# Eight-core Perceiver block: loads paced by scores, rows of ones by memset, stacked keys of batch 1 in halves

### What does this kernel compute?

```python
x = x + xattn(layernorm(x), ctx, ctx)   # x (16,64,128), ctx (16,1601,128); 16 heads of 8
#   q, k, v = linear(...); softmax(q k / sqrt(8)) v; then Wo, bo
x = x + mamba_and_mlp(layernorm(x))     # in_proj, conv of 4 taps, silu, scan over 64 steps,
#   gated RMS norm, out_proj; then layernorm, 128 -> 512 -> 128 with gelu
x = x + moe(layernorm(x))               # 8 experts of width 342, two picked by distance,
#   silu(x Wg + bg) * (x W1 + b1), W2, b2
```

### What does the change do?

The loads behind the attention's start are issued one at a time after given counts of finished exponentials instead of in groups after row maxima. The rows of ones of all slots come from memsets on VectorE and GpSimd, which write two bf16 ones as one float32 word, instead of two DMA copies. The stacked keys of batch element 1 are copied in two halves of the keys, each after its own splits. ScalarE issues the load of the second half of context 1. `ORDER` has another sequence, with the same units in it.

```diff
--- before.py
+++ after.py
@@ -30,6 +30,8 @@
 SLOTS = BC * G
 LKP = LK + 1
 
+TWO_ONES = 1.0019378662109375
+
 
 V_BK, V_MQ, V_R = 0, 1, 2
 V_LN1W, V_LN1B, V_LN2W, V_LN2B, V_CB, V_D, V_NW, V_FCB, V_BV, V_BQ, V_BQL = 4, 5, 6, 7, 8, 11, 13, 15, 19, 20, 24
@@ -62,15 +64,15 @@
 
 
 ORDER = (
-    "K0.0 K0.1 K0.2 x0.0 K0.3 q0.0",
-    "q0.1 q0.2 K1.0 K1.1 m2 q0.3 v0.0 m2 v0.1 m4 K1.2 m2 v0.2 m1",
-    "t0.0 m2 S0.0 S0.1 m2 K1.3 m1 S0.2 S0.3 m1 v0.3 S0.4 m1 P0.0 m1 S0.5 m2",
-    "t1.0 S0.6 P0.1 m1 S0.7 S1.0 m1 S1.1 m2 P0.2 P0.3 m1 S1.2 S1.3 m2 S1.4 P1.0",
-    "t2.0 m1 S1.5 P1.1 S1.6 m1 S1.7 m2 S2.0 P1.2 P1.3 S2.1 m1 S2.2 m1 v1.0 S2.3 m1 S2.4 m1 P2.0",
-    "t3.0 m1 S2.5 S2.6 m2 S2.7 P2.1 m1 S3.0 S3.1 m1 P2.2 P2.3 m1 S3.2 S3.3 m1 v1.1 m1 S3.4 m1 S3.5",
-    "t4.0 P3.0 P3.1 S3.6 m1 S3.7 m2 S4.0 P3.2 P3.3 m1 S4.1 m1 S4.2 v1.2 v1.3 S4.3 S4.4",
-    "t5.0 S4.5 m3 P4.0 P4.1 S4.6 m1 S4.7 m1 S5.0 m2 S5.1 P4.2 P4.3 S5.2 S5.3 m2 S5.4 m1 P5.0",
-    "t6.0 S5.5 S5.6 P5.1 m1 S5.7 m1 S6.0 m2 S6.1 P5.2 P5.3 S6.2 S6.3 f0.0 S6.4 S6.5 P6.0",
+    "K0.0 K0.1 x0.0 K0.2 q0.0",
+    "q0.1 K0.3 K1.0 m1 q0.2 q0.3 K1.1 m2 v0.0 m3 K1.2 m2 K1.3 m2 v0.1 m1",
+    "t0.0 m2 S0.0 S0.1 m2 v0.2 m1 S0.2 v0.3 S0.3 m1 S0.4 m1 P0.0 m1 S0.5",
+    "t1.0 S0.6 m2 S0.7 P0.1 m1 S1.0 S1.1 m3 P0.2 P0.3 m1 S1.2 S1.3 m1 S1.4 m1 P1.0",
+    "t2.0 S1.5 m1 P1.1 m1 S1.6 S1.7 m1 S2.0 m1 P1.2 P1.3 m1 S2.1 m1 S2.2 v1.0 S2.3 m2 S2.4 P2.0 m1 S2.5",
+    "t3.0 m1 S2.6 m1 S2.7 P2.1 P2.2 P2.3 S3.0 m1 S3.1 m1 v1.1 S3.2 m1 S3.3 m1 P3.0",
+    "t4.0 m1 S3.4 S3.5 m1 v1.2 m1 S3.6 m1 S3.7 P3.1 m1 S4.0 m1 S4.1 P3.2 P3.3 S4.2 m1 v1.3 S4.3 m2 S4.4",
+    "t5.0 m1 S4.5 P4.0 P4.1 S4.6 m2 S4.7 S5.0 m2 S5.1 P4.2 P4.3 m1 S5.2 S5.3 m2 S5.4 P5.0",
+    "t6.0 S5.5 S5.6 P5.1 m2 S5.7 S6.0 m2 S6.1 P5.2 P5.3 S6.2 S6.3 f0.0 S6.4 S6.5 P6.0",
     "t7.0 S6.6 S6.7 P6.1 S7.0 S7.1 P6.2 P6.3 S7.2 S7.3 S7.4 P7.0 S7.5 i1.0 S7.6 S7.7 P7.1 P7.2 P7.3 f1.1",
 )
 
@@ -258,8 +260,9 @@
         s_ctx1 = [sem(f"s_ctx1_{half}") for half in range(2)]
         s_wgu = [sem(f"s_wgu{e}") for e in range(E)]
         s_w2 = sem("s_w2")
-        s_ones = sem("s_ones")
-        s_stack = [sem(f"s_stack{s}") for s in range(SLOTS)]
+        s_ones, s_ones_b1 = sem("s_ones"), sem("s_ones_b1")
+        s_stack = [sem(f"s_stack{s}") for s in range(G)]
+        s_stack_b1 = [sem(f"s_stack_b1_{half}") for half in range(2)]
         (s_init, s_pconst, s_wsplit, s_cthi, s_ctlo, s_ln, s_xn, s_qlow, s_khi, s_qm0, s_qm, s_qm_b1, s_rowmax,
          s_shift, s_filled, s_by_act, s_by_dve, s_score, s_exp, s_pv, s_osum, s_rden, s_bv, s_xres) = [
             sem("s_" + n) for n in "init pconst wsplit cthi ctlo ln xn qlow khi qm0 qm qm_b1 rowmax shift filled "
@@ -309,21 +312,18 @@
             to = values[0:m, b, 4 * r:4 * r + n, :].rearrange("p k (g c) -> p (k g) c", c=VW)
             return copy(to[:, :, 1:VW - 1], o[0:m, 0:P * n].rearrange("p (a c) -> p a c", c=GH * HD))
 
-        def stack(queue, s, term):
-
-            b, g = slot_of(s)
-            queue.dma_start(k_stack[term:P:STEP, b, g, 0:LK],
-                            (k_lo if term == 2 else k_hi)[g:P:G, b, :]).then_inc(s_stack[s], 16)
-
-        def stack_half(queue, half, term):
-
-            ks = slice(0, 2 * CH) if half == 0 else slice(2 * CH, LK)
-            queue.dma_start(k_stack[term:P:STEP, 0, 0, ks],
-                            (k_lo if term == 2 else k_hi)[0:P:G, 0, ks]).then_inc(s_stack0[half], 16)
-
-        def stack_batch1(queue, term):
-            queue.dma_start(k_stack[term:P:STEP, 1, :, 0:LK],
-                            (k_lo if term == 2 else k_hi)[:, 1, :]).then_inc(s_stack[G], 16)
+        def stack(queue, s, term, ks, signal):
+
+            queue.dma_start(k_stack[term:P:STEP, 0, s, ks],
+                            (k_lo if term == 2 else k_hi)[s:P:G, 0, ks]).then_inc(signal, 16)
+
+        def half_of_keys(half):
+            return slice(0, 2 * CH) if half == 0 else slice(2 * CH, LK)
+
+        def stack_batch1(queue, half, term):
+            ks = half_of_keys(half)
+            queue.dma_start(k_stack[term:P:STEP, 1, :, ks],
+                            (k_lo if term == 2 else k_hi)[:, 1, ks]).then_inc(s_stack_b1[half], 16)
 
         def masked_queries(e, b, gs):
 
@@ -335,72 +335,66 @@
 
         @block.sync
         def _(sp):
-            def shift_rows(slots):
-
-                to = k_stack[TERMS:P:STEP].rearrange("p b g k -> p (b g) k")[:, slots, :]
-                sp.dma_start(to, k_stack[TERMS:P:STEP, 0, 0, :].unsqueeze(1).to_broadcast(to.shape)).then_inc(s_ones, 16)
-
             def load_expert(e):
                 if e >= NSTAGE:
                     sp.wait_ge(s_wsp, 2 * (e - NSTAGE) + 2)
                 sp.dma_start(wgu[:, e % NSTAGE], A["wgu"][:, e]).then_inc(s_wgu[e], 16)
-
-            def load_context1(half):
-                ks = slice(0, 2 * CH) if half == 0 else slice(2 * CH, LK)
-                sp.dma_start(ctx_in[:, 1, ks], A["ctx"][:, 1, ks]).then_inc(s_ctx1[half], 16)
 
             sp.dma_start(wkey[:], A["wkey"]).then_inc(s_wk, 16)
             sp.dma_start(x[:], A["x"]).then_inc(s_x, 16)
             sp.dma_start(ctx_in[:, 0, 2 * CH:], A["ctx"][:, 0, 2 * CH:]).then_inc(s_ctx0[1], 16)
             sp.wait_ge(s_ctx0[0], 16)
             sp.dma_start(wvq[:], A["wvq"]).then_inc(s_wvq, 16)
-            load_context1(0)
+            sp.dma_start(ctx_in[:, 1, 0:2 * CH], A["ctx"][:, 1, 0:2 * CH]).then_inc(s_ctx1[0], 16)
             sp.wait_ge(s_ones0, 1)
             for half in range(2):
                 sp.wait_ge(s_khi, 2 * half + 2)
-                stack_half(sp, half, 0)
-                stack_half(sp, half, 1)
+                stack(sp, 0, 0, half_of_keys(half), s_stack0[half])
+                stack(sp, 0, 1, half_of_keys(half), s_stack0[half])
                 sp.wait_ge(s_klo, 2 * half + 2)
-                stack_half(sp, half, 2)
-            load_context1(1)
-            shift_rows(slice(1, G))
+                stack(sp, 0, 2, half_of_keys(half), s_stack0[half])
+            sp.wait_ge(s_ones, 1)
             for s in range(1, G):
                 for term in range(TERMS):
-                    stack(sp, s, term)
-            shift_rows(slice(G, SLOTS))
+                    stack(sp, s, term, slice(0, LK), s_stack[s])
             load_expert(0)
             sp.dma_start(rows[:], A["rows"].to_broadcast([P, NR])).then_inc(s_rows, 16)
+            sp.wait_ge(s_ones_b1, 1)
+            for half in range(2):
+                sp.wait_ge(s_khi_b1, 2 * half + 2)
+                stack_batch1(sp, half, 0)
+                stack_batch1(sp, half, 1)
+                sp.wait_ge(s_klo_b1, 2 * half + 2)
+                stack_batch1(sp, half, 2)
             sp.dma_start(mid[:], A["mid"]).then_inc(s_mid, 16)
-            sp.wait_ge(s_khi_b1, NCH)
-            stack_batch1(sp, 0)
-            stack_batch1(sp, 1)
-            sp.wait_ge(s_klo_b1, NCH)
-            stack_batch1(sp, 2)
+            sp.wait_ge(s_stack_b1[1], TERMS * 16)
             load_expert(1)
+
+            def at_scores(s, u):
+
+                sp.wait_ge(s_exp, HALVES * s + u)
+
+            at_scores(3, 2)
             load_expert(2)
-
-            def after_slot(n):
-
-                sp.wait_ge(s_rowmax, n + 1)
-
-            after_slot(2)
+            at_scores(3, 6)
+            sp.dma_start(win[:], A["win"]).then_inc(s_win, 16)
+            at_scores(4, 2)
+            sp.dma_start(k1_full[:, 0:TAPS * CONV], A["cw"].to_broadcast([P, TAPS * CONV])).then_inc(s_cw, 16)
+            at_scores(5, 2)
             load_expert(3)
-            sp.dma_start(win[:], A["win"]).then_inc(s_win, 16)
-            after_slot(3)
-            sp.dma_start(k1_full[:, 0:TAPS * CONV], A["cw"].to_broadcast([P, TAPS * CONV])).then_inc(s_cw, 16)
-            after_slot(4)
+            at_scores(5, 6)
+            sp.dma_start(wout[:], A["wout"]).then_inc(s_wout, 16)
+            at_scores(6, 2)
             load_expert(4)
-            sp.dma_start(wout[:], A["wout"]).then_inc(s_wout, 16)
+            at_scores(7, 0)
             load_expert(5)
-            after_slot(5)
+            at_scores(7, 7)
             load_expert(6)
             sp.dma_start(wfc[:], A["wfc"]).then_inc(s_mlp, 16)
-            after_slot(6)
             sp.dma_start(wproj[:], A["wproj"]).then_inc(s_mlp, 16)
+            load_expert(7)
             sp.dma_start(bgu[:], A["bgu"]).then_inc(s_bgu, 16)
-            load_expert(7)
             for half in range(2):
-                after_slot(6 + half)
                 es = slice(E // 2 * half, E // 2 * half + E // 2)
                 sp.dma_start(w2[:, es], A["w2"][:, es]).then_inc(s_w2, 16)
 
@@ -414,6 +408,7 @@
             pool.memset(exponents[:, 0:6], -0.5).then_inc(s_pconst, 1)
             pool.memset(exponents[:, 6:8], 0.5).then_inc(s_pconst, 1)
             pool.memset(ones_mat[:], 1.0).then_inc(s_pconst, 1)
+            pool.memset(k_stack[:, 1].bitcast(F32), TWO_ONES).then_inc(s_ones_b1, 1)
 
             def power(asked, cols):
```

(10 more changed lines are left out.)

### What did one profiled run look like?

How to read it: one execution, slowest core, us unless ns; L and a number is a source line. 1 busy time by engine, 2 the same in 40 slices (tenths; PEclk the granted TensorE clock), 3 DMA queues, 4 the chain that set the end, 5 groups by cost and what they waited for, 6 DMA issues and landing times.

```text
span 109.5 us, 3559 instructions; the slowest of 8 cores (105.0 to 109.5 us)
## 1 busy us (share of the span) xinstructions
PE 94.9 (87%) x1302; PEld 71.0 (65%) x1302; DVE 68.4 (62%) x180; ACT 63.2 (58%) x154; POOL 61.8 (56%) x93
## 2 busy tenths in 40 slices
PE   5958996999979909999999999389989898799991
PEld 4625452556747606676776767379867777689990
DVE  5328897989966814497977266342334047988781
ACT  3075852588967805799999871047252554356650
POOL 1009999959989194038547999936705942900000
PEclk9999999999999996799999999976999999999999
DMA  2966287298988986006292333000000000000000
GB/s 26 215 190 252 75 235 277 91 180 297 406 207 235 265 283 190 6 2 222 31 229 85 135 138 135 18 9 0 0 0 0 0 0 6 0 3 6 0 0 24
DMA packets 5240, 12.25 MB, mean 112 GB/s; under 512 B 834, under 2 KB 1794, under 8 KB 5224
## 3 DMA queue, kind: packets, MB, share of 16 engines
q1 hardware_dynamic: 4936, 11.49, 34.1%
q10 hardware_dynamic: 288, 0.54, 2.1%
HBM read 8.79 MB, written 0.07 MB: 81 GB/s over the span
## 4 chain that ended last, share of the span: by engine, by line
PE 46%; POOL 15%; DMA 15%; DVE 10%; issue 6%; SPq 6%; ACT 1%; DVEq 0%; POOLq 0%
DMA k_stack<-k_lo 9%; PE ps L716 6%; DMA ctx_in<-in_ctx 6%; PE ps L628 6%; PE ps L692 5%; PE ps L854 5%; PE ps L756 4%; POOL wconv L503 4%; POOL w_lo L492 3%; POOL w_hi L487 2%; PE ps L839 2%; DVE half_max L1059 2%; POOL pow_out L420 2%; PE ps L840 2%; PE ps L845 2%
## 5 line engine op out<-in xcount | busy, mean ns | idle before, releaser
L1059 DVE TENSOR_REDUCE half_max<-ps 128x1 f32<-128x401 f32 x64 | 32.9, 569 | 10.7 <-PE ps L628 10.5
L922 ACT ACTIVATE probs<-ps 128x512 f32<-128x512 f32 (+1 forms) x64 | 29.9, 519 | 4.0 <-PE ps L692 3.5
L716 PE MATMUL ps<-probs,values 128*32 128x192 f32 (+2 forms) x448 | 16.4, 271 | 3.2 <-issue 3.2
L628 PE MATMUL ps<-k_stack,q_m 64*128 64x401 bf16 x64 | 17.3, 342 | 1.2 <-DMA k_stack<-k_lo 1.1
L692 PE MATMUL ps<-q_sc,k_stack 64*128 64x128 bf16 (+1 forms) x208 | 17.2, 222 | 0.1
L716 PEld LDWEIGHTS ps<-probs,values 128*32 128x32 f32 (+1 forms) x448 | 11.0, 110 | 4.6 <-issue 1.5
L586 PE MATMUL ps<-spin 128*128 128x256 bf16 x91 | 12.9, 296 | 1.2 <-DVE spin L999 1.2
L692 PEld LDWEIGHTS ps<-q_sc,k_stack 64*128 64x128 bf16 (+1 forms) x208 | 10.4, 96 | 2.6 <-ACT probs L922 0.3
L492 POOL TENSOR_TENSOR w_lo<-wgu,w_hi 128x684 bf16<-128x684 f32 x8 | 11.9, 1482 | 0.4
L628 PEld LDWEIGHTS ps<-k_stack,q_m 64*128 64x128 bf16 x64 | 5.7, 94 | 9.7 <-issue 4.4
L586 PEld LDWEIGHTS ps<-spin 128*128 128x128 bf16 x91 | 9.5, 108 | 3.1 <-DVE spin L999 1.2
(11 more groups left out here) (195 smaller groups left out, 180.0 us busy)
## 6 DMA issues: line engine op xcount, KB each, us to landing
wgu<-in_wgu SPq DMA_DIRECT2D x8, 342.0 KB, 5.1
w<-in_w SPq DMA_DIRECT2D x2, 690.0 KB
k_stack<-k_hi SPq DMA_DIRECT2D x2, 400.2 KB, 4.7
ctx_in<-in_ctx SPq DMA_DIRECT2D x2, 399.5 KB, 5.4
k_full<-in_cw SPq DMA_DIRECT2D x1, 768.0 KB, 9.3
k_stack<-k_hi SPq DMA_DIRECT2D x6, 100.1 KB, 3.3
mid<-in_mid SPq DMA_DIRECT2D x1, 456.0 KB, 5.4
ctx_in<-in_ctx ACTq DMA_DIRECT2D x1, 401.0 KB, 5.2
```

The costliest lines, as they stand in the source:

```text
L628: last = pe.matmul(o[:, 0:CH], q_m[rows_, b, g].rearrange("p r q -> p (r q)"), keys_stack(a)[rows_, chunk(c)], start=True, stop=True)
L716: last = pe.matmul(ps[32 * group:32 * group + 32, SUMS_BANK, cols], values[0:m, b, k, VW * g + at:VW * g + at + 32], probs[0:m, n % NPROB, ...
L922: nc.scalar.activation(probs[0:m, n % NPROB, 0:k, P * p:P * p + P], ps[0:m, bank, 0:P * k].rearrange("p (k c) -> p k c", c=P), ACT.Exp, sc ...
L1059: dve.tensor_reduce(half_max[:, a % 2, p, c:c + 1], o[:, 0:CH], AX.X, ALU.max).then_inc(s_by_dve, 1)
```

### How long did it take before?

| | value |
|---|---|
| median of 3 runs | 111.95 us (111.62 to 116.42) |
| profiled execution, its own time | 111.33 us |
| its span, slowest core (core 4) | 109.5 us |
| spans of the 8 cores | 105.0 to 109.5 us |
| busy on core 4: TensorE, VectorE, ScalarE, GpSimd | 94.9, 68.4, 63.2, 61.8 us |
| DMA on core 4 | 12.25 MB, mean 112 GB/s |

### Did it help?

Change in run time: -4.2%.

The changed kernel takes 106.71 us (median of 10 runs, 105.64 to 109.13), the kernel before beside it 111.85 us. The ratio is 0.958, 95% interval 0.949 to 0.966: 4.2% faster. The ratios with an interval leave out the executions in a slower state of the cores, the medians take all of them. The profiled execution took 107.02 us, with spans of 100.7 to 105.1 us.

A forecast was written before the change was run, and what follows sets the result against it. TensorE sets the pace from about 8 to 58 us; 109.5 - 2.9 - 0.5 + 0.7 = 106.8 us of span, plus 2.4 us gives 109.2, taken as 108.9 as other cores' stalls should shrink; range 106.3 to 112.0.

The forecast's parts named there:

- The stall of 2.91 us goes with the pacing: TensorE on the slowest core, at 38.22 us: spreading the loads over counts of exponentials removes the stall, minus 2.9 us.
- TensorE's own instructions come late behind a deep queue of loads: Reading of the 2.91 us stall at 38.22 us: loads fed back to back at 38.74 delay TensorE's instructions.
- The stacks come 1.2 us earlier, of which 0.5 counts: Stacks of slot 1: ones copy and context load leave the queue ahead, 1.2 us earlier start, 0.5 us counted.
- The new memsets cost nothing: Rows of ones: three slots take about 2.1 us on VectorE, and GpSimd idles 6.99 us before its first power.
- The order was taken as neutral: New sequence of TensorE's work in the attention: the forecast sum has no term for it.
- A shorter stall of 0.7 us in the burst behind the attention: After the last slot's exponentials: experts, projections and last weights come in one burst, 0.7 us added back.
- GpSimd's backlog stays: After the attention: nothing is removed, the backlog still ends with the power at 70.39 us and simply starts earlier.

### Why was the prediction right, and where it was not?

The prediction was 108.9 us (106.3 to 112.0), faster; measured were 106.71 us. The direction held and so did the range, near its lower end; the gain was forecast at 3.0 us and came out at 5.1. In spans of the slowest core the forecast was 109.5 to 106.8 us, and the profile after has 105.1; the rest is that the median stood 2.4 us above the profiled span before and 1.6 after.

The gain has two causes of about the same size: stacked keys that come sooner, and loads that no longer stop TensorE. Stacked keys first: with the old order of work and the old issue of the weights, the rows of ones by memset, the two halves of batch 1's stack and the context load from ScalarE brought the kernel from 112.0 to 109.4 us. And TensorE no longer runs into a burst of weight loads in the middle of the attention, behind which its own instructions came late: with the loads issued as before and all else changed the kernel took 110.5 us in place of 106.7, and between 34 and 42 us TensorE stopped again on "issue", for 1.79 to 3.43 us on seven of eight cores; with the paced loads alone the kernel before fell from 112.2 to 109.8 us. Both together, in the old order, are worth 8.1 us (112.17 to 104.05). On the mean span of the eight cores the stacks are worth 4.2 us alone, the pacing 2.6 and both 7.6, so on the average core they nearly add up; on the slowest core the first alone gains less, since earlier stacks bring TensorE sooner to the burst, where it then stopped for up to 4.02 us. The third finding is a loss: the new order costs 2.7 us of this again (106.71 against 104.05, 2.0 us by the mean spans).

That the sum came out near is in part luck. The prediction had too little for the stacks and nothing for the loss through the order, and these two errors have opposite signs.

- **"The stall of 2.91 us goes with the pacing."** Right in mechanism, too small in size. On the slowest core the stop is followed by a stretch with a granted clock of 0.73 from 42 to 48 us, though TensorE is busy there all the time. The prediction counted the stop and left out the clock behind it. Undoing the pacing costs 3.8 us by the medians and 3.2 us by the mean spans. The Trainium skill, in "TensorE: Matmul & The Clock Gate", Part 1, describes this gate, with 1.2 GHz after idling and 2.4 GHz when warm. The trace agrees in that the lower clock stands behind the stop on this core; core 0 of the same profile stopped for 1.81 us at 38.5 us and kept its full clock. On three other cores the fall, at 32.8 to 33.9 us, stands behind shorter stops and waits of 0.42 to 0.84 us for stacked keys, so the lower clock is not the price of the burst alone.
- **"TensorE's own instructions come late behind a deep queue of loads."** Right for what the traces can show. The stop goes and comes with the dense loads (DMA share from 30 to 42 us: 0.85 before, 0.34 after, 0.84 with the old issue), and it ended 1.44 us after a late 16 KB packet of instructions, as 39 of the 40 stops over 0.8 us on "issue" between 20 and 60 us in all profiles ended 1.2 to 1.8 us after one. The prediction pointed at the loads issued at 38.74 us, but TensorE had stopped at 38.22 already: the loads in flight were of those issued from 27.05 to 32.20 us, three experts and two more weights, 2.1 MB in all. What holds the packet up among them is not shown.
- **"The stacks come 1.2 us earlier, of which 0.5 counts."** The step that failed most in size. The 1.2 us themselves are right (slot 1's stack issued at 12.67 us in place of 13.93), but the stack side alone is worth 2.6 us by the medians and 4.2 by the mean spans. Copying the rows of ones by DMA again costs 2.2 us, and copying batch 1's stack whole again, behind the load of `mid`, about 1.3 us. The halves were not in the sum at all, though the chain of the kernel before runs through the copy of batch 1's stack for 6.41 us from 26.31 us on (TensorE did other work meanwhile, and at the end it waited 0.40 us for the copy on this core and 0.4 to 1.1 us on six others). The prediction priced only the start of slot 1, and its 0.5 was a guess at what other work would hide.
- **"The new memsets cost nothing."** Right: 2.06 us for the three slots, 2.1 forecast, in idle time.
- **The order was taken as neutral.** Wrong: with the old order put back the kernel took 104.05 us. Most of the loss lies ahead of the first maximum, which comes 1.6 us later on the mean of the cores (19.3 against 17.7 us), and every core waits there in one of two ways. On five of eight cores of the changed kernel TensorE waits 1.9 to 2.6 us for the first stack, until 13.1 to 14.5 us. With fewer projections ahead, ScalarE issues the 400 KB of context 1 sooner, on these cores within 0.32 us of the last small copy of the stack (9.38 against 9.70 us on core 0), and this copy lands late. On the three cores where the load follows by 0.44 us there is no such wait, but these had waited 1.1 to 1.2 us shortly before for the normalised x from VectorE, which the new order asks for one projection sooner; no core waits for it with the old order. With the load moved behind the stack the wait shrinks, but 1.3 to 2.0 us of waiting for the context replace it.
- **"A shorter stall of 0.7 us in the burst behind the attention."** Right that one is left, wrong in its place: behind 58 us no matmul of any core waits more than 0.2 us for "issue", and the 1.23 us are lost inside the attention, at 48.6 us on core 0, where the load of expert 3 had been issued at 47.40. Behind the attention something else costs about as much: six cores in place of two have a stretch at 1.2 GHz there, and the mean time from the last maximum to the end rises from 50.4 to 51.2 us. In three pairs of kernels that differ in the issue of the weights alone, the paced one takes 0.7 to 1.0 us longer there on the mean of the cores (51.2 against 50.2 us for the changed kernel). Why is open.
- **"GpSimd's backlog stays."** Right on the slowest cores: from the last maximum to the power it is 12.45 us in both kernels, to the end 51.6 us before and 51.5 after.

The Trainium skill says in "DMA: Bandwidth & Descriptors", Queues, rings and completion order, that each DMA engine takes packets in turn from the queues that have work. That fits the late stack: a large load on ScalarE's queue shares the engines with the small copy on SyncE's. That it matters whether the load follows by 0.2 or by 0.44 us is this case's own measurement.

### What carries over to other kernels?

Where the busiest engine stops on "issue" while many loads are in flight, look at when the loads are issued, not only at whether their data come in time, and price the lower clock behind the stop as well. Two changes that each bring the same engine past an obstacle need not add up on the slowest core: test them together and apart, and look at the mean over the cores beside the slowest. Price every long transfer in the chain that the change touches, not only the stop that stands out. When a schedule is made anew beside other changes, put the old one back once: here the rest of the change was worth 8.1 us, and the new order took 2.7 of them away.

### What did the runs show of the hardware?

- On five cores of the changed kernel ScalarE issued a 400 KB load between 0.32 us before and 0.20 us after the issue of a 50 KB copy on SyncE's queue, and TensorE waited 1.9 to 2.6 us for the copy (3.53 us in the chain of core 0); on the three where it followed by 0.44 us TensorE did not wait for the copy. With the old issue of the weights in the same order, three cores (0.30 us before to 0.15 us after) waited 2.1 to 2.6 us and the five with 0.37 us or more 0.3 us at most. The rows of core 0 (waiting) and of core 2 (not waiting):

```profile
9.38 0.33 ACTq L900 DMA_DIRECT2D ctx_in<-in_ctx  x1
...
9.70 0.59 SPq L317 DMA_DIRECT2D k_stack<-k_lo  x1
...
13.32 0.49 PE L622 MATMUL ps<-k_stack,q_m 64*128 64x401 bf16 x1 [2.64 <-DMA k_stack<-k_lo]
```

```profile
10.19 0.46 SPq L317 DMA_DIRECT2D k_stack<-k_lo  x1
...
10.63 0.33 ACTq L900 DMA_DIRECT2D ctx_in<-in_ctx  x1
...
12.18 0.33 PE L622 MATMUL ps<-k_stack,q_m 64*128 64x401 bf16 x1 [0.24 <-DVE q_m L1045]
```

- A memset of the same bytes takes half the time when it is written as float32 words: 801 words in 0.73 us in the changed kernel, 1602 bf16 elements in 1.39 us in the one before. Where the pattern repeats every four bytes, this is free to take.
- TensorE's stops on "issue" end 1.2 to 1.8 us after the end of a 16 KB packet of instructions on DMA queue q8 (39 of 40 stops over 0.8 us). Under dense loads (DMA share 0.84 to 0.90 from 30 to 42 us) such a packet came late enough to stop TensorE for up to 4.02 us.
- With the loads paced a stop of 1.23 us on "issue" is left (core 0, 48.6 us), behind the issue of the conv weights (768 KB at 43.22) and of expert 3 (342 KB at 47.40). Pacing makes such stops fewer and shorter and does not rule them out.
